# Four layers of conditioned blocks on one core: 17 short rows of two layers in fp32, heads of the first unit one at a time, maxima's transposes moved

**Trace summary.** One profiled execution on the slowest core, in us unless ns is written; L12 is line 12 of the kernel. 1 busy time (PEld: TensorE's weight loads), 2 busy tenths in 40 slices (PEclk: granted clock), 3 DMA queues, 4 the chain that ended last, 5 costly groups with the idle time before them and its releaser, 6 DMA issues.

```text
span 667.2 us, 11082 instructions
## 1 busy us (share of the span) xinstructions
PE 461.7 (69%) x3478; PEld 279.6 (42%) x3478; DVE 451.7 (68%) x1410; ACT 318.7 (48%) x454; POOL 272.8 (41%) x659
## 2 busy tenths in 40 slices
PE   2535966745736747567956987797699566886876
PEld 1302423413413424335744654475367433554544
DVE  7465687878878877766477665667675767647362
ACT  1312532623624525526837773593668275263521
POOL 6310156666656565555442552354235525101100
PEclk9755556756757857767977996698779779679999
DMA  7530621610200101102000020011002000100000
GB/s 197 154 89 1 195 81 44 205 50 7 74 15 28 55 0 55 28 0 81 2 2 0 4 78 2 0 40 44 1 0 69 14 1 29 54 1 1 2 10 27
DMA packets 47515, 29.04 MB, mean 44 GB/s; under 512 B 6036, under 2 KB 45534, under 8 KB 47332
## 3 DMA queue, kind: packets, MB, share of 16 engines
q1 hardware_dynamic: 46486, 27.90, 14.5%
q10 hardware_dynamic: 972, 0.44, 0.4%
HBM read 22.28 MB, written 5.94 MB: 42 GB/s over the span
## 4 chain that ended last, share of the span: by engine, by line
PE 38%; DVE 26%; issue 15%; POOL 11%; ACT 5%; DMA 2%; SPq 2%; ACTq 1%; POOLq 0%; DVEq 0%
PE A L1942 11%; PE D L1965 7%; DVE nm L1208 3%; PE O L1772 3%; PE D L1733 3%; DVE sc L1218 3%; PE A L1947 2%; DVE xh L1142 2%; DVE vb L1410 2%; DVE Pt L1273 2%; PE D L1977 2%; POOL qsc L799 2%; POOL qsc L804 2%; DVE cut L1093 2%; DVE nm L1220 2%
## 5 line engine op out<-in xcount | busy, mean ns | idle before, releaser
L1003 ACT ACTIVATE PT<-A 128x1024 f32<-128x1024 f32 x96 | 98.1, 1022 | 75.9 <-PE A L1758 75.5
L1942 PE MATMUL A<-h2T,W 128*128 128x256 f32 (+1 forms) x240 | 91.1, 474 | 0.4
L1733 PE MATMUL D<-KS,QS 54*128 54x256 bf16 x384 | 45.6, 320 | 62.4 <-DVE nm L1208 57.2
L929 ACT CAST sc<-D 128x512 bf16<-128x512 f32 x96 | 55.8, 584 | 69.2 <-PE D L1733 69.0
L797 POOL TENSOR_SCALAR qsc<-vb 64x1 f32<-64x1 f32 x64 | 19.3, 302 | 162.1 <-DVE vb L1410 162.1
L1208 DVE TENSOR_REDUCE nm<-D 128x2 bf16<-128x512 f32 x96 | 66.3, 691 | 24.6 <-PE D L1733 23.8
L1772 PE MATMUL O<-PT,V 128*32 128x256 f32 x768 | 66.1, 466 | 6.4 <-DVE ob L1239 5.9
L751 POOL TENSOR_TENSOR rstd<-ve,mhalf 128x2 f32<-128x2 f32 x24 | 16.9, 703 | 88.3 <-DVE ve L1134 88.3
L1942 PEld LDWEIGHTS A<-h2T,W 128*128 128x128 f32 (+1 forms) x240 | 42.5, 223 | 23.1 <-issue 18.2
L1733 PEld LDWEIGHTS D<-KS,QS 54*128 54x128 bf16 x384 | 14.9, 101 | 86.4 <-issue 54.8
L959 ACT ACTIVATE G<-A 128x1024 f32<-128x1024 f32 (+1 forms) x48 | 33.4, 701 | 30.6 <-PE A L1947 29.7
(11 more groups left out here) (277 smaller groups left out, 995.8 us busy)
## 6 DMA issues: line engine op xcount, KB each, us to landing
parts_scratch<-parts SPq DMA_DIRECT2D x36, 144.0 KB
QS<-parts_scratch SPq DMA_DIRECT2D x144, 36.0 KB
KS<-parts_scratch SPq DMA_DIRECT2D x132, 36.0 KB
W<-in_L_cond_w_dram SPq DMA_DIRECT2D x10, 288.0 KB
gates<-gates_scratch SPq DMA_DIRECT2D x3, 576.0 KB, 5.3
W<-in_L_cond_W_dram SPq DMA_DIRECT2D x1, 1134.0 KB
WF<-in_L_cond_w_dram SPq DMA_DIRECT2D x5, 216.0 KB
x<-in_x_dram SPq DMA_DIRECT2D x4, 144.0 KB, 3.6
```

Of the source, the lines that this page charges most:

```text
L929: release(nc.scalar.copy(sc[:, h // 2, :, :], D(name)[:, :].rearrange("p (n k) -> p n k", n=NT)), name)
L1003: release(nc.scalar.activation(PT[:, n % NPT, :, :], A(name)[:, :, :], ACT.Exp, scale=SCALE), name)
L1733: last = mm(d[e][:, k * T:(k + 1) * T], QS[i][rows, h // 2, k * P:(k + 1) * P], KS[i][rows, h // 2, :], start=True, stop=True)
L1942: mm(o, W1[L][:, e, c * P:c * P + rows], h2T[:, :], start=True, stop=False)
```

**Starting point.**

| | before |
|---|---|
| median of 3 runs (lowest, highest), us | 671.16 (669.26, 675.68) |
| profiled execution: its time, us | 668.94 |
| profiled execution: span in the trace, us | 667.2 |
| granted TensorE clock, mean | 0.766 |
| TensorE (PE) busy, us | 461.7 (69%) |
| weight loads (PEld) busy, us | 279.6 (42%) |
| VectorE (DVE) busy, us | 451.7 (68%) |
| ScalarE (ACT) busy, us | 318.7 (48%) |
| GpSimd (POOL) busy, us | 272.8 (41%) |

**Reference program.**

```python
def layer(x, c):                                   # x: [4, 256, 144]
    sh1, sc1, g1, sh2, sc2, g2 = split(silu(c) @ W_ada + b_ada, 6)
    h = layernorm(x) * (1 + sc1) + sh1             # [256, 144] per batch
    q, k, v = heads(h @ W_qkv + b_qkv)             # contraction over 144 rows + the bias
    x = x + g1 * (softmax(q @ k.T * 9 ** -0.5) @ v @ W_proj + b_proj)
    h = layernorm(x) * (1 + sc2) + sh2
    return x + g2 * (gelu(h @ W_fc1 + b_fc1) @ W_fc2 + b_fc2)   # layer 2: top 2 of 4 experts
# fourth: x + (z @ expm(A(c)) - z) @ U.T, with z = x @ U and U from qr(P)
```

**Modification.** In the first and the third layer (`split(L)` false) the short rows are no longer cut: their 16 rows and one bias row stay fp32, in two copies at partitions 0 and 32 (`WqkvR`, `W1R`, `hF`, `h2F`), and two output chunks are done in turn, one with the rows at 0, the other with those at 32, into different PSUM banks. The second layer keeps the bf16 parts; its five weight cuts have other places in the loop. The first unit's scores are made one head at a time, with the third unit's input transposed after head 7 and the gate rows after head 11. The maxima's transposes follow the last product with V.

```diff
-    CUTS = [(0, None), (0, 0), (1, None), (1, 0), (1, 1), (1, 2), (1, 3), (2, None), (2, 0)]
-    CUT_AT = {(0, 2): 2, (0, 4): 3, (1, 2): 4, (1, 5): 5, (2, 2): 6, (2, 5): 7, (3, 2): 8}
+    CUTS = [None, 0, 1, 2, 3]
+    CUT_AT = {(0, 4): 0, (1, 2): 1, (2, 2): 2, (3, 2): 3, (4, 2): 4}
+    PAIR = 32
+    KR = CR + 1
+    def split(L):
+        return EXPERTS[L] > 1
...
@@ SyncE: loads of the short rows in fp32 (loads of shorts 0 and 1 of CUTS now stand where 2 and 3 stood)
+            def load_rest(into, dst, w, bias, n):
+                for at, cols in ((0, n), (PAIR, min(n, FF if n == FF else 2 * C))):
+                    load(into, dst[at:at + CR, 0:cols], w[P:C, 0:cols])
+                    load(into, dst[at + CR:at + KR, 0:cols], bias[0:cols].unsqueeze(0))
             load_modulation(0)
             load_x(0)
-            load_short(0)
             load_qkv(0)
+            sp.wait_ge(rest_set, 1)
+            load_rest(qr_in, WqkvR, t["qkv"][0], t["b_qkv"][0], 3 * C)
...
-            load_short(1)
+            load_rest(w1r_in, W1R, t["w1"][0][0], t["b1"][0][0], FF)
...
@@ VectorE
-            cut_weights(0)
-            cut_input(0)
             normalise(ln_no(1, 1), 1)
             second_parts(0)
             key_rows(1)
-            cut_input(1)
...
-            cut_weights(1)
...
-                    if g == 2 and u >= 1 and (u - 1) // B != 1:
...
-                        cut_mlp_input(u - 1)
...
-                    if g == H // 2 - 1 and u + 3 < NU and norm_at(u)[1] < g:
+                    if g == H // 2 - 1 and u + 3 < NU and norm_at(u)[1] < g and split((u + 3) // B):
                         cut_input(u + 3)
...
-                if u + 3 < NU and norm_at(u)[1] == H // 2:
+                if u + 3 < NU and norm_at(u)[1] == H // 2 and split((u + 3) // B):
                     cut_input(u + 3)
@@ TensorE: qk_of
+                if not split(L):
+                    if u % B == 0:
+                        pe.wait_ge(qr_in, 16 * 4 * (L // 2 + 1))
+                    names = [("qk", u, j) for j in range(2)]
+                    d = [d_take(name) for name in names]
+                    for k in range(2):
+                        both = [(d[j][0:c, k * T:(k + 1) * T], slice((lo + k) * c, (lo + k + 1) * c), PAIR * j)
+                                for j, (lo, hi) in enumerate(QKJ[L]) if lo + k < hi]
+                        for o, cols, at in both:
+                            mm(o, Wqkv[:, L, cols], hT[:, :], start=True, stop=False)
+                        last = [mm(o, WqkvR[at:at + KR, cols], hF[at:at + KR, :], start=False, stop=True)
+                                for o, cols, at in both]
+                        for j, (lo, hi) in enumerate(QKJ[L]):
+                            if lo + k == hi - 1:
+                                d_give(last[j], names[j])
+                    return
@@ TensorE: v_of
-                    last = mm(o, hS[:, k * P:(k + 1) * P], WqkvS[:, L, 2 * C:3 * C], start=False, stop=True)
+                    h, w = (hS, WqkvS) if split(L) else (hF[0:KR], WqkvR[0:KR])
+                    last = mm(o, h[:, k * P:(k + 1) * P], w[:, 2 * C:3 * C], start=False, stop=True)
@@ TensorE: scores of the first unit
+            def one_head(u, h):
+                i, rows = u % NQ, slice(ODD * (h % 2), ODD * (h % 2) + KS_ROWS)
+                name = ("s", u, h)
+                d = d_take(name)
+                if h == 0:
+                    pe.wait_ge(stk_in[i], 16 * STACKS * (u // NQ + 1))
+                for k in range(NT):
+                    last = mm(d[:, k * T:(k + 1) * T], QS[i][rows, h // 2, k * P:(k + 1) * P],
+                              KS[i][rows, h // 2, :], start=True, stop=True)
+                d_give(last, name)
@@ TensorE: fc1
+                if not split(L):
+                    if part == 0 and u % B == 0:
+                        pe.wait_ge(w1r_in, 16 * 4 * (L // 2 + 1))
+                    both = [(c, P if c < FC else FR, PAIR * i) for i, c in enumerate(((0, 2), (1, 3), (4,))[part])]
+                    for c, rows, at in both:
+                        mm(A(name)[0:rows, c % FC, :], W1[L][:, e, c * P:c * P + rows], h2T[:, :],
+                           start=True, stop=False)
+                    for c, rows, at in both:
+                        last = mm(A(name)[0:rows, c % FC, :], W1R[at:at + KR, c * P:c * P + rows],
+                                  h2F[at:at + KR, :], start=False, stop=True)
...
@@ TensorE: the order
-            for h in range(0, H, 2):
-                scores(0, h)
+            for h in range(H):
+                one_head(0, h)
+                if h == T1_AFTER:
+                    input_transposed(2)
+                if h == GATE_AFTER:
+                    gate_rows()
             maxima(0)
-            input_transposed(2)
-            gate_rows()
             qk_of(2)
...
-                    if g == H // 2 - 1 and u + 1 < NU:
-                        maxima(u + 1)
                     if u + 3 < NU and g == norm_at(u)[1]:
                         input_transposed(u + 3)
...
                 if u < NU:
                     values(u, HG - 1)
+                if u + 1 < NU:
+                    maxima(u + 1)
```

More of the change, by code:

```diff
@@ L68, in hidden_chunks, with rest_rows @@
         return groups
+    def split(L):
+        return EXPERTS[L] > 1
+    def rest_rows(L):
+        return SR if split(L) else PAIR + KR
     def experts_before(u):
@@ L157, in cond_sequence_kernel @@
     d_order += [("ada", 1), ("rep", 1), ("ada", 2), ("rep", 2)]
-    d_order += [("s", 0, h) for h in range(H)] + [("nm", 0), ("t1", 2), ("gate",)] + qk_jobs(2)
+    T1_AFTER, GATE_AFTER = 7, 11
+    for h in range(H):
+        d_order += [("s", 0, h)] + {T1_AFTER: [("t1", 2)], GATE_AFTER: [("gate",)]}.get(h, [])
+    d_order += [("nm", 0)] + qk_jobs(2)
     for u in range(NU + 1):
@@ L294, in cond_sequence_kernel @@
         Wqkv = sb("Wqkv", [P, NL, 3 * C])
-        WqkvS = sb("WqkvS", [SR + 3, NL, 3 * C], BF16)
+        WqkvS = sb("WqkvS", [SR + 3, 3 * C], BF16)
+        WqkvR = sb("WqkvR", [PAIR + KR, 3 * C])
+        W1R = sb("W1R", [PAIR + KR, FF])
         gm = sb("gm", [P, 2 * H])
-        gmr = sb("gmr", [SR + 3, 2 * H])
+        gmr = sb("gmr", [PAIR + KR, 2 * H])
         Wp = sb("Wp", [P, NL, OG, C])
         W1 = [sb(f"W1_{L}", [P, EXPERTS[L], FF]) for L in range(NL)]
-        W1S = [sb(f"W1S_{L}", [SR + 3, EXPERTS[L], FF], BF16) for L in range(NL)]
+        W1S = sb("W1S", [SR + 3, NE, FF], BF16)
         WF = sb("WF", [SR + 3, 2, FF])
@@ L399, in cond_sequence_kernel @@
         wf_in = [sem(f"wf_in{i}") for i in range(2)]
+        qr_in = sem("qr_in")
+        w1r_in = sem("w1r_in")
+        rest_set = sem("rest_set")
+        xh_set = sem("xh_set")
         w_cut = sem("w_cut")
@@ L568, in load_short @@
             def load_short(c):
-                L, e = CUTS[c]
-                w, bias, n = (t["qkv"][L], t["b_qkv"][L], 3 * C) if e is None else (t["w1"][L][e], t["b1"][L][e], FF)
+                e = CUTS[c]
+                w, bias, n = (t["qkv"][1], t["b_qkv"][1], 3 * C) if e is None else (t["w1"][1][e], t["b1"][1][e], FF)
                 if c >= 2:
@@ L638, in _ @@
                              gscr[:, L, :, :].unsqueeze(0).to_broadcast([P, B, 2, C])).then_inc(gates_in[L], 16)
-            load_short(2)
-            load_short(3)
+            load_short(0)
+            load_short(1)
             store_parts(2)
@@ L658, in _ @@
                         skew_row(r)
-                for c in {0: (4, 5), 1: (6, 7), 2: (8,)}.get(u, ()):
+                for c in {1: (2,), 2: (3,), 3: (4,)}.get(u, ()):
                     load_short(c)
+                if u == 3:
+                    written(sp, ("v", B - 1))
+                    load_rest(qr_in, WqkvR, t["qkv"][2], t["b_qkv"][2], 3 * C)
+                if u == B + 1:
+                    written(sp, ("g", B - 1, 1))
+                    load_rest(w1r_in, W1R, t["w1"][2][0], t["b1"][2][0], FF)
                 if u + 1 < NU:
@@ L690, in _ @@
             nc.gpsimd.tensor_copy(identb[:, :], ident[:, :]).then_inc(ident_set, 1)
+            nc.gpsimd.memset(WqkvR[:, :], 0.0).then_inc(rest_set, 1)
+            nc.gpsimd.memset(xh[:, :, C:P + SR], 0.0).then_inc(xh_set, 1)
+            for L in (0, 2):
+                link(nc.gpsimd.memset(modr[:, L, :, :], 0.0))
+                nc.gpsimd.memset(modr[:, L, 0:4:3, :], 1.0).then_inc(rest_set, 1)
             link(nc.gpsimd.memset(mhalf[:, :], -0.5))
@@ L869, in modulate @@
                                      scale=mod[:, L, 1, b:b + 1], bias=mod[:, L, 0, b:b + 1])
-                release(nc.scalar.activation(hF[:, :], D(("t1", u))[0:SR, T:2 * T], ACT.Identity,
-                                               scale=modr[:, L, 1, b:b + 1], bias=modr[:, L, 0, b:b + 1]),
+                r = rest_rows(L)
+                release(nc.scalar.activation(hF[0:r, :], D(("t1", u))[0:r, T:2 * T], ACT.Identity,
```

(78 more changed lines are left out.)

**Estimate beforehand.** Bound by each unit's serial chain (short-row cuts on DVE, maxima, products with V), no engine full. Opening -17, first layer -3, second-layer iterations -10, third layer -5: sum -35 us, to 636 us, range 622 to 654.

**Outcome.** The kernel now needs 3.3% more time.

The change makes the kernel slower: 698.47 us, median of 4 runs (688.65 to 700.82), against 670.21 us (now four runs, 667.9 to 675.68), ratio 1.0332, 95% interval 1.0172 to 1.0493. By that ratio the loss is some 22 us, by the medians 28. (The ratio takes two of the four runs, 697.95 and 688.65 us; the other two lie over 1.5% above the fastest.) The profiled execution took 697.95 us, and its span is 696.1 us.

A forecast was written before the change was run, and what follows sets the result against it.

The forecast's parts named there:

- DVE would be relieved by some 38 us, about half of it on the chain: Removed input, MLP and weight cuts: about 38 us of DVE, of which perhaps half lies on the serial chain.
- The opening would gain 17 us: Opening: cuts before first product and scores 7 us, maxima overlapping scores 4, short-row transfer 6; together -17 us.
- A pair would run side by side and add about 0.43 us: Two fp32 short products on different rows, 0.85 us each against 0.21, run side by side; a pair adds about 0.43.
- Third layer: the sum had -5 us: Third layer: four MLP cuts gone against added pairs, and three shorter tails: -5 us.
- Second-layer iterations would gain 10 us: Four iterations at -2.5 us each: input cut -1.6, pairs +0.85, last product with V off the chain; -10.
- the last product with V no longer waits: Second-layer iterations: this 1.81 us product no longer waits for the maxima and leaves the chain.
- the third layer's cut: Second-layer iterations: the third layer's input cut goes, -1.6 us, while its pairs come, +0.85.
- The way to slower: Pairs not side by side: each short product 0.64 us more over eight units, about 50 us, 685 us; slower 0.05.

**Why the prediction was wrong.**

The forecast was 636 us, 35 us faster; the kernel became slower, 698.47 against 670.21 us (ratio 1.0332). The main cause: the fp32 short products run on 17 of the array's 128 rows, and while they fill TensorE's time, the granted clock mostly stays at its lower level, 1.2 GHz. The sum of the forecast had no term for that: it left the clock as it was. With the same pairs in the same order over 64 rows in place of 17 (weights of zero in the others), the kernel took 665.02 us, 1.2% under the kernel before, where the change is 3.3% over it. Between the two traces that is 33 us (spans of 696.1 and 663.3 us), of which the opening has 8.4 us, the first layer's iterations 10.6 and the third layer's 13.4. It takes both few rows and fp32: with the same 17 rows in the same pairs, but in bf16, the kernel took 661.48 us.

Point by point:

- *DVE would be relieved by some 38 us, about half of it on the chain.* The first part held: its busy time fell from 451.7 to 411.6 us. The second did not. With the short rows in bf16 on 17 rows, so that the cuts are gone and the products cheap, the kernel took 661.48 us; with the new order alone, and every cut in place, 664.79 us. The form brings new costs of its own, but cuts and form together are worth 0.6%. With fp32 pairs over 64 rows the ratio to the kernel before was 0.9885, with the order alone 0.9837, so without the loss by the clock the change still gains no more than its order. A share of the chain does not tell that the next chain is almost as long.
- *The opening would gain 17 us.* It gained 4.0 (114.7 to 110.7 us up to the first exponential of the second unit). The sum for the opening had the cuts and the waits, and left out that the first units' products are fp32 too: q, k and v of the first unit took 8.4 us on TensorE at the lower clock (two long products 1.99 us), where 3.9 us stood on the chain before, and ate the earlier start. With 128 or 64 rows the opening gained 13.7 and 12.4 us, so most of the waits had been read rightly.
- *A pair would run side by side and add about 0.43 us.* Side by side it ran: 1.06 to 1.16 us for two products at the lower clock, where one alone takes 0.85. But a pair does not cost what one product does. The rows it was read from stood in a stretch at 1.2 GHz, and at that clock a pair adds 1.15 less the two bf16 products of 0.21, so 0.73 us; and each change between 128 and 17 rows adds to the long products as well, 2.00 us for two in place of 1.71. Per pair that is 1.0 us and not 0.43.
- *Prices were read at one clock, and what the new products do to the clock was put at nothing.* This is the step that failed most. Third layer: the sum had -5 us, measured were +22 (129.5 to 151.5 us). The granted clock in its four fc1 blocks was 0.68, 0.72, 1.00 and 1.00 before, and 0.50, 0.50, 0.84 and 0.50 after. From the last fc1 to the end, with fc2 and the rotation, it was 0.91 or more before and 0.50 after, 13.7 against 24.7 us, which alone is half of the 22. In the last fc1 TensorE had work for 11.2 us without a gap and the clock stayed at 0.50. The Trainium skill ("TensorE: Matmul & The Clock Gate", part 1) has the gate follow how busy the engine has been; busy in the sense of having work it was here, so by that rule alone the clock would have risen in this stretch, and it did not.
- *Second-layer iterations would gain 10 us.* They lost 5.6. That the last product with V no longer waits shortened nothing: with the order alone these four iterations took 240.9 us, against 239.7. From the end of the maxima to the projection went 4.1 us before and 3.7 after, as the division of that product on DVE follows the maxima in either kernel. The q and k products took back what the third layer's cut had cost, 6.0 us for four chunks where four times 1.06 us were read. But neither rows nor fp32 explain the whole loss here: these iterations took 244.8 us with pairs of 64 rows, 244.7 with 128 rows and 245.5 with bf16. In the last of the four (62.0 us before, 64.6 to 65.1 in these kernels and in after) the q and k products ran at a granted clock of 0.50, where it was 1.00 before; why it stood low just there stays open.
- *The way to slower was that pairs do not run side by side.* That the kernel could become slower was right and the mechanism wrong: the pairs do run side by side. With products of 17 rows one after the other the kernel took 728.02 us, so the pairs help, by some 30 us.

What the runs do not settle: they show that more rows let the clock rise sooner, 64 or 128 with weights of zero included, but not which quantity the chip looks at; with 17 rows one after the other it did rise in the last fc1. A bf16 product added to each chunk of fc1 let it rise in some blocks and left the kernel as slow as the change, 707.31 us (ratio 1.0455). And of the 62 us between 17 and 128 rows one after the other, the part that is the clock and the part that is the change of rows (0.2 us for two products at full clock) were not measured apart.

**What to carry to other kernels.**

An fp32 product on few rows may cost no more than a full one and still be dear, because it can leave TensorE at half its clock for all that runs beside and behind it; compare the granted clock of a stretch, not only its busy share. Where rows are to spare, fill them with zero weights: at one clock it cost no time that shows here (a pair took 1.16 us over 64 rows and 1.15 over 17), and it brought 33 us. And before a busy engine's work is moved to another, try the kernel with that work simply made cheap: here 40 us of DVE were worth 0.6%, for the kernel with bf16 products on 17 rows.

**What the runs showed of the hardware.**

- The granted clock depends on more than whether TensorE has work: it stood at 0.50 over 11.2 us of gapless work with fp32 products of 17 and 128 rows in turn, and rose 1.7 us into the same block when all had 128 rows. With the same 17 rows in bf16 it was 0.87 over the last 25 us.
- Two fp32 products of 256 columns took 0.86 us at full clock among their like, and 1.06 us after a change between 128 and 17 rows; 1.71 and 2.00 us at half. The Trainium skill ("TensorEngine Tiling (Array Packing)", key properties) says that a change of tiling mode drains the engine; these rows agree with it.
- Two fp32 products of 17 rows on different row groups took 1.15 us at half clock and 0.63 at full, against 1.71 and 0.86 one after the other over all rows.
- The recorded clock of a trace can read 1.00 from its start without having been there: up to 77 us in after, where products had the lengths of the half clock (two long ones 1.99 us).
